# Order of the scores, maxima and product entries in TensorE's attention loop

**Profiler page.** The page is one execution under the profiler, slowest core; times in us unless marked ns, Lnnn a source line. Parts: engine busy times, 40 slices in busy tenths (PEclk is TensorE's granted clock), DMA queues, the critical chain, the costliest instruction groups (busy, mean ns, idle before and its releaser), DMA issues.

```text
span 229.6 us, 4218 instructions; the slowest of 8 cores (228.4 to 229.6 us)
## 1 busy us (share of the span) xinstructions
PE 214.7 (94%) x1604; PEld 159.7 (70%) x1605; DVE 160.8 (70%) x260; ACT 116.2 (51%) x192; POOL 75.0 (33%) x83
## 2 busy tenths in 40 slices
PE   5999997998999998999999999999987999999990
PEld 1678686767877774666666566655645998999980
DVE  6697698775589579688889898556386396654235
ACT  6448761123112336968785755677457726422112
POOL 8457799075000001117203511121112980600002
PEclk9999999999999999999999999999999999999997
DMA  6998596968996962455441300403199900000002
GB/s 138 232 384 212 173 256 179 209 153 251 136 296 187 259 191 95 120 156 144 135 140 26 118 1 4 137 17 126 19 284 323 320 19 0 4 0 0 3 0 91
DMA packets 13840, 31.78 MB, mean 138 GB/s; under 512 B 2200, under 2 KB 5464, under 8 KB 13692
## 3 DMA queue, kind: packets, MB, share of 16 engines
q1 hardware_dynamic: 13820, 31.50, 49.3%
HBM read 25.47 MB, written 5.90 MB: 137 GB/s over the span
## 4 chain that ended last, share of the span: by engine, by line
PE 64%; DVE 15%; ACT 7%; DMA 6%; issue 3%; POOL 3%; SPq 1%; POOLq 0%; DVEq 0%; ACTq 0%
PE ps_gu L1231 12%; PE ps_s L1088 10%; PE ps_m L1054 9%; PE ps_y L1117 9%; PE ps_t L995 9%; PE ps_d L1241 6%; DMA wqk_raw<-in_wqk 4%; DVE rope_t L715 3%; PE ps_m L1154 3%; DVE xT_l L702 2%; DMA k_parts<-part_l 2%; ACT prob L655 2%; DVE w_l L844 2%; PE ps_m L1059 2%; DVE part_l L722 2%
## 5 line engine op out<-in xcount | busy, mean ns | idle before, releaser
L655 ACT ACTIVATE prob<-ps_s 128x512 f32<-128x512 f32 x96 | 51.0, 605 | 21.0 <-PE ps_s L1088 20.9
L803 DVE TENSOR_REDUCE neg<-ps_m 128x2 f32<-128x1024 f32 x32 | 38.5, 1223 | 9.5 <-PE ps_m L1059 9.3
L524 POOL TENSOR_SCALAR_AFFINE_SELECT prob<-prob 128x512 f32<-128x512 f32 x16 | 10.3, 641 | 90.2 <-ACT prob L655 90.2
L1088 PE MATMUL ps_s<-q_op,k_op 128*128 128x256 f32 (+1 forms) x128 | 34.6, 371 | 0.9 <-ACT prob L655 0.8
L1054 PE MATMUL ps_m<-k_op,q_op 128*128 128x512 f32 x96 | 30.6, 400 | 0.4 <-DVE neg_far L803 0.4
L1117 PE MATMUL ps_y<-prob,v 128*17 128x128 f32 (+1 forms) x480 | 23.9, 324 | 0.0
L1088 PEld LDWEIGHTS ps_s<-q_op,k_op 128*128 128x128 f32 x128 | 19.5, 189 | 6.2 <-ACT prob L655 3.3
L466 POOL TENSOR_TENSOR w_l<-w_raw,w_h 128x1536 fp32r<-128x1536 f32 x5 | 18.4, 3678 | 9.7 <-ACT w_h L572 6.5
L803 DVE TENSOR_REDUCE neg_far<-ps_m 128x2 f32<-128x1024 f32 x16 | 19.5, 1221 | 2.6 <-PE ps_m L1054 2.5
L1054 PEld LDWEIGHTS ps_m<-k_op,q_op 128*128 128x128 f32 x96 | 16.6, 188 | 4.3 <-DVE neg_far L803 1.8
L1117 PEld LDWEIGHTS ps_y<-prob,v 128*17 128x17 f32 x480 | 11.4, 97 | 7.1 <-issue 2.3
(11 more groups left out here) (170 smaller groups left out, 430.2 us busy)
## 6 DMA issues: line engine op xcount, KB each, us to landing
w_raw<-in_w_ffn SPq DMA_DIRECT2D x11, 768.0 KB, 7.9
k_op<-k_parts SPq DMA_DIRECT2D x24, 256.0 KB, 4.0
xs<-in_x SPq DMA_DIRECT2D x8, 256.0 KB, 6.6
k_parts<-part_h SPq DMA_DIRECT2D x4, 512.0 KB, 5.4
k_parts<-part_l SPq DMA_DIRECT2D x4, 512.0 KB, 6.5
wqk_raw<-in_wqk SPq DMA_DIRECT2D x3, 512.0 KB, 10.9
q_op<-q_parts SPq DMA_DIRECT2D x12, 128.0 KB, 4.1
table<-in_tables SPq DMA_DIRECT2D x1, 1024.0 KB, 9.4
```

What stands on the lines that cost most here:

```text
L655: act.activation(prob[:, w % NPROB, pair], ps_s[:, (y - 1) % NS], ACT.Exp, scale=D ** -0.5).then_inc(s_exp, 1)
L803: nc.vector.tensor_reduce(to, ps_m[:, e % 2], axis=AX.X, op=ALU.max, negate=True).then_inc(ring_read, 1)
L1088: last = nc.tensor.matmul(to, k_op[n % NBUF][:, pair, j * P:(j + 1) * P], q_op[:, :, PAIRS * n + pair, lo:QW], start=True, stop=True)
```

**Starting point.**

| what | before |
|---|---|
| time, median of 3 runs | 232.37 us |
| the profiled execution: its own time | 231.32 us |
| the profiled execution: span of its slowest core | 229.6 us |
| TensorE matmul busy | 214.7 us (94%) |
| VectorE busy | 160.8 us (70%) |
| ScalarE busy | 116.2 us (51%) |
| GpSimd busy | 75.0 us (33%) |
| chain that ended last: TensorE, VectorE, ScalarE | 64%, 15%, 7% |
| one exponential (128x512), mean of 96 | 605 ns |
| one reduction of a maxima entry (128x1024), mean of the 32 into `neg` | 1223 ns |

**Computes.**

```python
x = x + _layernorm(_L0_attn_ref(_layernorm(x), w_attn, w_proj, adapter_wte, gating))
x = x + _layernorm(_L0_ffn_ref(_layernorm(x), W_gate, W_up, W_down))

def _L0_attn_ref(x, w_attn, w_proj, adapter_wte, gating):
    ...
    scores = jnp.einsum('bhqd,bhkd->bhqk', q, k) / jnp.sqrt(hd)
    scores = jnp.where(causal, scores, -jnp.inf)
    attn = jax.nn.softmax(scores, axis=-1)
    y = jnp.einsum('bhqk,bhkd->bhqd', attn, v)
    ...
    y = y + jnp.einsum('bhqk,xhkd->bhqd', ascores, av)
    ...
    return jnp.einsum('btc,oc->bto', y, w_proj)
```

**Change tried.** At an even step only the small entry and the two scores entries are put. At an odd step TensorE puts its scores, then the maxima entries of the even step and of the odd one, then (from the third step on) both products. So in a pair of steps four scores entries follow one another, then two maxima entries, then two products. The order of entries in the ring stays as it was, and so does every wait, and what the other engines do.

```diff
@@ -1180,9 +1180,11 @@
                         project_beside(u)
                     scores(n, u, pair)
 
-                for entry in maxima_of(n + 2)[u:u + 1]:
+                if w % 2 == 0:
+                    continue
+                for entry in maxima_of(n + 2)[u - 1:u + 1]:
                     put(entry)
-                if w % 2 and w > LAG:
+                if w > LAG:
                     product(w - LAG - 1)
                     product(w - LAG)
```

**Forecast.** The prediction took TensorE, issuing without a break, to bound the loop. From 232.4 us it added 7.0 us of stalls and took off 0.6 us regained: 238.8 us, 8 times in 10 between 236.0 and 241.0.

**Effect.** Change in run time: +7.1%.

| | before | after |
|---|---|---|
| time, median | 232.56 us | 249.16 us (248.58 to 249.48) |
| ratio, 95% interval | | 1.0715 [1.0679, 1.0751] |
| span of the profiled execution | 229.6 us | 247.4 us |
| TensorE matmul busy | 214.7 us | 221.4 us |
| VectorE busy | 160.8 us | 167.7 us |

The kernel is 16.6 us slower. In the profiled core 16.0 us lie between the first and the last "turn" entry, and 0.9 us between the first scores entry of the loop and the first "turn" entry (3.57 us, 2.64 before). Behind the loop nothing changed: from the last scores entry to the end of the span it is 229.6 - 161.4 = 68.2 us before and 247.4 - 179.2 = 68.2 us after. Two engines are busier by about 7 us though the work is the same, so some instructions took longer.

The account below looks back on a forecast made before the run.

Parts of the forecast that it names:

- TensorE has no room in the loop: In the loop TensorE issues without a break from step to step, so whatever it loses goes to the end.
- The fourth scores entry waits for the first one's exponential, since there are three banks: In head groups 0 to 5, a TensorE stall of 0.39 us in each of 18 pairs of steps, 7.0 us in all.
- 0.6 us of TensorE's waits for VectorE come back: TensorE's loads wait 1.8 and 0.8 us in the loop for a maxima bank; 0.6 of these 2.6 us is regained.

**Why the prediction had the direction right and the size wrong.**

The prediction was 238.8 us (236.0 to 241.0), and 249.16 us was measured. The loss was forecast at 6.4 us (7.0 us of new stalls less 0.6 us regained) and was 16.6 us. It has two causes of about equal size, and the prediction had one of them: the fourth scores entry waiting for its bank. The other is that a short VectorE instruction (the min that joins the two halves of a group's maxima) now meets two long subtractions of GpSimd, stands still until they end, and stops TensorE behind it. With GpSimd's subtractions held back behind the min, the kernel took 241.67 us.

The sizes can also be read in the traces, from the first scores entry of the loop to the last "turn" entry of the profiled core:

| kernel | first scores entry | last turn entry | between |
|---|---|---|---|
| before | 84.85 us | 148.62 us | 63.77 us |
| changed | 85.73 us | 166.43 us | 80.70 us |
| changed, GpSimd's subtractions behind the min | 86.72 us | 159.21 us | 72.49 us |
| the same, one maxima entry ahead of the fourth scores entry | 85.77 us | 150.94 us | 65.17 us |

**TensorE has no room in the loop: right.** What the loop lost came out at the end: it grew by 80.70 - 63.77 = 16.9 us, and the kernel by 16.6 us.

**The fourth scores entry waits for the first one's exponential, since there are three banks: right.** With the other cause taken away the kernel took 241.67 us, 9.2 us over before, and TensorE's scores waited for exponentials in all 18 pairs of steps. The distance from the first to the fourth scores entry was 1.22 us on average, which is the distance forecast, so the wait itself is the forecast 0.39 us a pair and 7.0 us in all. With one maxima entry put ahead of the fourth scores entry on top of that, the kernel took 233.59 us: 8.1 us less between the medians and 72.49 - 65.17 = 7.3 us less in the loop.

**0.6 us of TensorE's waits for VectorE come back: not seen.** The 2.6 us of waits before the change, of which 0.6 us were to come back, are waits of weight loads, and most of that time lies behind matmuls that are still running. The matmuls themselves stood still for VectorE for 0.4 + 0.3 = 0.7 us before, and for 0.8 us with the other cause taken away (waits of TensorE's matmuls in the loop: total us, times, longest; the first two lines before, the third with GpSimd held back):

```profile
PE ps_m L1054 <- DVE neg_far L803: 0.4, 1, 0.4
PE ps_m L1064 <- DVE neg L803: 0.3, 1, 0.3
PE ps_m L1066 <- DVE neg L805: 0.8, 1, 0.8
```

The loads of maxima entries did stop waiting for VectorE (1.8 us before, none now), and no time came back by it. The loop of that kernel grew by 72.49 - 63.77 = 8.7 us, which is 1.7 us over the 7.0 us of stalls: 0.45 us is the longer wait in front of the first "turn" entry (0.80 us, 0.35 us before), and the rest was not isolated.

**The step that failed: the sum stopped at TensorE's queue.** It priced what the new order does to TensorE's own waits, and held no term for what it does to the time at which VectorE's instructions run beside GpSimd's; that term was put at nothing without a reason, and it measured 7.5 us. The new order puts a group's last maxima behind the last scores. GpSimd's work starts from the exponentials of those scores, and VectorE's min from those maxima. Before, the min came first by 0.67 us; after, it came 0.18 us behind the start of GpSimd's subtraction and stood still until its end. This happened in the two groups that have such a subtraction: mins of 4.37 and 3.30 us instead of 0.17 us, TensorE idle for 3.02 and 1.95 us in front of a maxima entry, and then about 3 us at half clock each time on the slowest core. On four of the eight cores the second stop left the clock at 1.00. This is shown from both sides. With GpSimd made to start behind the min, and nothing else changed, the kernel fell from 249.16 to 241.67 us and both mins to 0.17 us. With the old order of TensorE and the min alone moved one reduction later, into the subtraction, the kernel rose from 232.44 to 240.95 us and the mins to 4.29 and 3.20 us.

The split of the 16.6 us by medians: 7.5 us the blocked min with the clock that it costs, 8.1 us what the move of one maxima entry gives back, 1.1 us over (7.5 + 8.1 + 1.1 = 16.7, within the spread of the medians). By the loop of the profiled cores it is 8.2, 7.3 and 1.4 us. Of the last part 0.43 us is shown: in the kernel with both remedies the min meets GpSimd's short masking instruction, and in the one step where one core escaped that, the step was 0.43 us shorter than on the seven others.

The trace of before held the warning. The min started only 0.84 us ahead of the subtraction in both groups (104.38 against 105.22 us, 124.78 against 125.62 us), and it hangs on a maxima entry that the change puts behind a further 0.55 us of scores and the stall. The Trainium skill, "SBUF — State Buffer", section "Who interferes with whom", says that a VectorE instruction with two SBUF inputs contends with a GpSimd instruction that reads SBUF, that the shared pair of ports is an exclusive lock, and that the order of issue decides which of the two blocks. The traces here agree: the 0.17 us min lasted 4.37 us and ended with the subtraction. The same section says that a VectorE instruction with at most one SBUF input, outside the 2-port modes, is free of it. The trace agrees: reductions from PSUM took 1.23 us inside a running subtraction, as outside.

On the clock, the rows of the changed kernel show 0.50 (1.2 GHz) right behind the 3 us without matmuls, from 113.8 to 116.8 us, and 0.98 in the stretch after it. With GpSimd held back, the 0.39 us stalls at every pair left it at 1.00 (85 to 161 us). The Trainium skill, "TensorE: Matmul & The Clock Gate", section "What's actually happening", says that the half-rate clock is the idle state and that activity releases it. The trace agrees in direction.

**What to carry to other kernels.**

When an order changes on one engine, follow the new time of each entry to the engines that it feeds, and look for pairs of VectorE instructions with two SBUF operands and long GpSimd instructions that come closer than the shift: here 0.8 us of distance was worth 7.5 us. If they can meet, let the long one start behind the short one (here a wait of half a microsecond on GpSimd, which had room). With a ring of three banks, put other work ahead of the entry that would be the fourth in a row: one maxima entry ahead of it was worth 8.1 us. And when a wait is to be counted as time that can come back, take the idle time of the matmuls and not that of the weight loads: here 2.6 us of waiting loads held 0.7 us of idle matmuls.

**What the runs showed of the hardware.**

- A blocked VectorE instruction shows no idle time: its own row grows, here from 0.17 to 4.37 us for 128x4 elements. A mean over a group hides it; the longest of the group, or the engine's busy time rising with unchanged work (160.8 to 167.7 us), shows it.
- GpSimd's masking instruction on a tile in SBUF (0.64 us) holds the min as well when it starts first: 0.65 us instead of 0.17 us. Where both started at 113.55 us on one core, the min took 0.17 us and the masking 0.67 us.
- The stop of 3.02 us in the changed kernel cost nearly half as much again through the clock: the two maxima matmuls and the product entries behind it spread from 113.79 to 116.78 us, 2.99 us. The same stretch at full clock (111.57 to 113.22 us in the kernel with GpSimd held back) took 1.65 us, so 1.3 us were lost on top of the 3.02 us. A stop of 1.95 us had no such price on four of the eight cores and up to 15.00 - 13.76 = 1.2 us on the others.
